# A GRU with a quantised layer behind it: another order for the last seven steps, and another way to write the last two

## The chip, the cores and the metric

The kernel runs on one core of a Trainium2 chip. The metric is device time in microseconds (us), lower is better. TensorE (PE) multiplies, VectorE (DVE), ScalarE (ACT) and GpSimd (POOL) do the rest, SyncE (SP) issues nearly all DMAs. TensorE's granted clock has two levels, 2.4 GHz (1.00 in the tables) and 1.2 GHz (0.50).

## The reference

Input `x` is 64 sequences of 64 steps of 512 numbers; `cond` (64 x 512) is the first state.

```python
def cell(h, x):                                   # scanned over the 64 steps
    gi = x @ W_ih + b_ih;  gh = h @ W_hh + b_hh   # 512 -> 3 x 512
    r = sigmoid(i_r + h_r);  z = sigmoid(i_z + h_z)
    n = tanh(i_n + r * h_n)
    return (1 - z) * n + z * h
# h of every step, token by token:
scale = max(max|h|, 1e-7) / 127
q = clip(round(h / scale), -128, 127)             # int8
ffn = (q @ weight.T) * scale * w_scale + bias     # to float16
out = x + ffn
```

## The kernel before

A step's state is held as 128 partitions x 256 columns: the lower 64 partitions are the batch with the first half of the 512 features, the upper 64 the batch with the second half. Two steps make a pair; a trip of the loop is four steps (two pairs); trips 0, 1 and 15 are written out, 2 to 14 are a hardware loop. Steps are numbered 0 to 63, pairs 0 to 31 (`LAST` is 31).

A step on TensorE, in the order written (`body` in the tensor block): it waits for `hT`, multiplies it with `W_hh` into `ps_rz` and `ps_n` (`h_products`: 16 pieces of 512 columns, 16 of 256), then does filling work, waits for h, transposes it (`transpose_h`), and does a last bit of filling. VectorE adds the input's part `gi` to `ps_rz`, ScalarE takes the sigmoid, VectorE makes the argument of the tanh, ScalarE takes it, POOL gives `z*h` and `1-z`, VectorE makes h, and ScalarE copies the transposed h to `hT`.

The filling work is of three kinds. *gi* (`gi_matmuls`): x of a pair times `W_ih`, 12 products of 128x512 in each of three banks (`ps_gi_rz0`, `ps_gi_rz1`, `ps_gi_n`), 36 a pair, made one pair ahead; here each product is called a piece. VectorE takes a bank out (`take_gi`), and only then may the next pair write it. *FFN* (`ffn_products`): four matmuls of 128x512 for a pair two behind. *The small transpose* (`transpose_inv`): 1/scale, spread over 128 columns by VectorE (`invert`, `inv_wide`), is turned to lie along the tokens of `hT`, as the quantising (`quantize`) works on `hT`, whose tokens lie along the columns.

Behind the FFN, VectorE scales (`scale_acc`), POOL adds the bias and x (`finish_y`), and SP stores (`store_y`). SP's queue is in order: load x two pairs ahead, load x by tokens for the pair before (`load_x_tok`), store. At the end, behind step 63, VectorE quantises step 62 and 63 through `hT` (`quantize_last`), TensorE multiplies them together in two halves of the columns, VectorE scales and adds each half, and SP issues four stores. Each engine runs its instructions in the order written; semaphores join them.

The lines that matter in a profile of this kernel: L538 and L545 are the products with `W_hh`, L517 is gi, L562 the FFN, L554 the small transpose, L525 the transposes of h, L298 the copy to `hT`, L449 the add to `ps_rz`, L473 the op that makes h, L363 to L369 maximum and scale, L376 and L379 the inverse, L408 to L417 the quantising, L637 and L492 to L498 the end.

## Time and profile before

| | |
|---|---|
| median of 3 runs | 694.3 us (692.35 to 695.38) |
| the profiled execution: time, span | 697.99 us, 696.2 us |
| mean granted clock of TensorE | 0.982 |
| busy: TensorE, VectorE, POOL, ScalarE | 97%, 67%, 27%, 16% of the span |
| share of the chain that ended last | TensorE 92%, SP's queue 3%, DMA 2% |

The shares are means over the whole span; what happens at the end is seen only by reading the last 90 us by themselves. Times of rows are counted from the span's start.

### The profile page before, as it was taken

What the parts mean: (1) busy time and instruction counts of PE and PEld (TensorE: products, weight loads), DVE (VectorE), ACT (ScalarE), POOL (GpSimd) and SP (SyncE); (2) the same over time, 40 slices, a digit from 0 to 9 for tenths busy, and PEclk for the clock granted to TensorE, in tenths of its full rate; (3) what the DMA queues carried; (4) which work ended last, traced back from release to release, by engine and by line L of the source; (5) the groups of instructions that cost most, each with busy time, mean ns of one, the idle gap of its engine ahead of it and who ended that gap; (6) DMA issues with size and microseconds to landing.
All of it is one profiled execution on the core that took longest, in us unless ns stands there. A gap on an engine that the chain in (4) does not pass through costs nothing.

```text
span 696.2 us, 10329 instructions
## 1 busy us (share of the span) xinstructions
PE 675.4 (97%) x3504; PEld 379.7 (55%) x3504; DVE 469.8 (67%) x1081; ACT 113.0 (16%) x239; POOL 187.3 (27%) x228
## 2 busy tenths in 40 slices
PE   8899999999999999999999999999999999999883
PEld 5555555565565565555555555556556555555421
DVE  5656776766676666676676677666667666667646
ACT  6111111111111111111111111111111111111100
POOL 1211331223232223233132233222323223323203
PEclk9999999999999999999999999999999999999976
DMA  9700101111101111100111110111110111110012
GB/s 296 266 6 0 37 11 47 46 45 45 44 6 41 45 45 45 45 16 29 45 45 45 45 30 15 45 45 45 45 45 7 38 45 45 45 45 22 9 31 60
DMA packets 19709, 33.34 MB, mean 48 GB/s; under 512 B 3056, under 2 KB 4720, under 8 KB 19696
## 3 DMA queue, kind: packets, MB, share of 16 engines
q1 hardware_dynamic: 19552, 32.91, 16.6%
q10 hardware_dynamic: 144, 0.26, 0.1%
q8 instruction: 7, 0.11, 0.1%
q14 instruction: 6, 0.05, 0.0%
HBM read 24.77 MB, written 8.39 MB: 48 GB/s over the span
## 4 chain that ended last, share of the span: by engine, by line
PE 92%; SPq 3%; DMA 2%; DVE 1%; POOL 1%; issue 1%; ACT 0%; POOLq 0%; ACTq 0%
PE ps_rz L538 33%; PE ps_gi_rz L517 25%; PE ps_n L545 15%; PE ps_gi_n L517 12%; PE ps_ffn L562 4%; PE ps_hT L525 2%; DMA fbias_row<-ffn_bias 1%; PE ps_tok L554 1%; SPq L202 1%; SPq L221 1%; DMA x_tok<-x 0%; SPq L211 0%; SPq L215 0%; SPq L218 0%; DVE y_tok L498 0%
## 5 line engine op out<-in xcount | busy, mean ns | idle before, releaser
L538 PE MATMUL ps_rz<-whh,hT 128*64 128x512 f32 x1024 | 238.4, 608 | 1.0 <-ACT hT L298 1.0
L538 PEld LDWEIGHTS ps_rz<-whh,hT 128*64 128x64 f32 x1024 | 68.9, 139 | 137.7 <-issue 114.1
L275 POOL TENSOR_TENSOR zh<-rz,h 128x256 f32<-128x256 f32 x64 | 47.0, 734 | 358.9 <-ACT rz L316 348.3
L449 DVE TENSOR_TENSOR ps_rz<-ps_rz,gi 128x512 f32<-128x512 f32 x64 | 44.8, 700 | 133.1 <-PE ps_rz L538 133.1
L545 PE MATMUL ps_n<-whh,hT 128*64 128x256 f32 x1024 | 121.4, 379 | 0.0
L545 PEld LDWEIGHTS ps_n<-whh,hT 128*64 128x64 f32 x1024 | 73.5, 137 | 64.3 <-issue 36.6
L517 PE MATMUL ps_gi_rz<-wih_hi,x_hi 128*128 128x512 f32 x240 | 102.4, 427 | 2.1 <-POOL x_lo L258 2.1
L517 PE MATMUL ps_gi_rz<-wih_lo,x_hi 128*128 128x512 f32 x240 | 94.6, 394 | 0.0
L517 PE MATMUL ps_gi_rz<-wih_hi,x_lo 128*128 128x512 f32 x240 | 94.3, 393 | 0.0
L355 DVE TENSOR_TENSOR gi<-ps_gi_rz,bias_rzn 64x512 f32<-64x512 f32 x124 | 85.4, 689 | 10.4 <-PE ps_gi_rz L517 8.5
L316 ACT ACTIVATE rz<-ps_rz 128x512 f32<-128x512 f32 x64 | 38.2, 597 | 292.6 <-DVE ps_rz L449 292.6
L258 POOL TENSOR_TENSOR x_lo<-x_raw,x_hi 128x512 fp32r<-128x512 f32 x31 | 39.5, 1273 | 131.4 <-ACT x_hi L293 131.4
L355 DVE TENSOR_TENSOR gi<-ps_gi_n,bias_rzn 64x256 f32<-64x256 f32 x128 | 54.0, 422 | 23.1 <-PE ps_gi_n L517 18.3
L517 PEld LDWEIGHTS ps_gi_rz<-wih_hi,x_hi 128*128 128x128 f32 x240 | 46.9, 195 | 20.3 <-issue 14.4
L517 PE MATMUL ps_gi_n<-wih_hi,x_hi 128*128 128x512 f32 x124 | 56.8, 458 | 0.0
L298 ACT ACTIVATE hT<-ps_hT 128x256 f32<-128x256 f32 x65 | 24.9, 383 | 161.7 <-PE ps_hT L525 161.7
L517 PEld LDWEIGHTS ps_gi_rz<-wih_lo,x_hi 128*128 128x128 f32 x240 | 45.3, 189 | 9.7
L517 PE MATMUL ps_gi_n<-wih_lo,x_hi 128*128 128x512 f32 x124 | 48.9, 394 | 0.0
L517 PEld LDWEIGHTS ps_gi_rz<-wih_hi,x_lo 128*128 128x128 f32 x240 | 45.5, 190 | 5.9
L517 PE MATMUL ps_gi_n<-wih_hi,x_lo 128*128 128x512 f32 x124 | 48.3, 390 | 0.0
L320 ACT ACTIVATE ps_n<-ps_n 128x256 f32<-128x256 f32 x64 | 23.6, 368 | 112.4 <-DVE ps_n L461 112.4
L161 POOL TENSOR_TENSOR ffn<-acc_scaled,fbias_row 128x512 f16<-128x512 f32 x31 | 40.1, 1293 | 3.9 <-DVE acc_scaled L425 3.9
(83 smaller groups left out, 602.9 us busy)
## 6 DMA issues: line engine op xcount, KB each, us to landing
x_raw<-x_cols SPq DMA_DIRECT2D x32, 256.0 KB, 2.7
x_tok<-x SPq DMA_DIRECT2D x64, 128.0 KB, 2.8
out<-y_tok SPq DMA_DIRECT2D x62, 128.0 KB, 2.3
wih<-W_ih SPq DMA_DIRECT2D x11, 256.0 KB, 5.5
whh<-W_hh SPq DMA_DIRECT2D x4, 512.0 KB, 8.6
whh<-W_hh SPq DMA_DIRECT2D x4, 256.0 KB, 10.4
bias_rzn<-b_ih SPq DMA_DIRECT2D x2, 192.0 KB, 6.2
bias_hh<-b_hh SPq DMA_DIRECT2D x2, 192.0 KB, 6.7
```

Source lines behind the costliest of these rows:

```text
L161: eng.tensor_tensor(ffn16[:], acc_scaled[:], fbias_row[:], ALU.add).then_inc(ffn16_ready, 1)
L258: pool.tensor_tensor(x_lo[:, s], x_raw[:, s], x_hi[:, s].bitcast(F32), ALU.subtract).then_inc(x_lo_ready, 1)
L275: pool.tensor_tensor(zh[:], rz[:, HALF:RZ], h[:, s % 2], ALU.mult).then_inc(zh_ready, 1)
L298: act.activation(hT[:, slot].rearrange("p k b -> p (k b)"), ps_hT[:, 0:2 * P], ACT.Copy).then_inc(hT_ready, 1)
L316: act.activation(rz[:], ps_rz[:], ACT.Sigmoid).then_inc(rz_ready, 1)
L320: act.activation(gate, gate, ACT.Tanh).then_inc(n_ready, 1)
L355: last = dve.tensor_tensor(gi[rows, ps, t2, cols], src, bias_rzn[rows, cols], ALU.add)
L449: dve.tensor_tensor(ps_rz[:], ps_rz[:], gi[:, ps, t2, 0:RZ], ALU.add).then_inc(rz_pre_ready, 1)
L517: last = pe.matmul(gi_bank(p, i)[:], xs[:, ps, k], ws[:, k, cols], start=(k == 0 and part == 0), stop=(k == K - 1 and part == 2))
L538: last = pe.matmul(ps_rz[half * B:(half + 1) * B, :], hT[:, slot, 2 * j + kh], whh[:, k, half * RZ:(half + 1) * RZ], start=(i == 0), stop= ...
L545: last = pe.matmul(ps_n[half * B:(half + 1) * B, 0:HALF], hT[:, slot, 2 * j + kh], whh[:, k, N0 + half * HALF:N0 + (half + 1) * HALF], sta ...
L562: last = pe.matmul(ps_ffn[:], q[:, 2 * j + kh], ffn_w[:, k], start=(i == 0), stop=(i == K - 1))
```

## The change

Four things change.

1. **gi of the last two pairs.** Its 72 pieces stood in steps 57 (21), 58 (15), 59 (21) and 60 (15). They now stand in 57 to 61: 15, 15, 15, 12, 15, of which the last three of each step stand behind the transposes of h. To follow this, VectorE's takes of the banks move to steps 59 to 62.
2. **Matmuls on ones.** `keep_clock` multiplies a tile of ones into a bank that is free by then. Nothing reads the result. There are 28 of them: 4, 2 and 3 in step 62, 4 + 12 behind step 63's work, 3 among the last transposes.
3. **The last two steps are quantised one by one, with the batch on partitions** (`tail_step`): VectorE takes the maximum of h, joins the two halves of the partitions, scales, clips and rounds h itself, and TensorE transposes the rounded values (`transpose_tail_q`), ScalarE copies them (`copy_qT`) and eight matmuls of 64x256 follow (`tail_products`). Step 62 is done inside step 63, its output by ScalarE and POOL; step 63 behind its h, its output by VectorE. No `inv_wide`, no small transpose and no x by tokens is needed for them; x, w_scale and bias are loaded in that layout by eight loads at the head of trip 1. Pair 30's output moves to the very end, VectorE adding the bias, POOL adding x, SP and ScalarE each storing a half.
4. **Trip 14 is written out too**, so that the steps can differ; the loop runs trips 2 to 13.

First place: TensorE in step 62, from the small transpose of step 61 on. Before (`ps_tok<-ident,inv_wide` is the small transpose, `ps_ffn` the FFN):

```order
L554 MATMUL ps_tok<-ident,inv_wide 128x128 [waits inv_wide_ready]
L525 MATMUL ps_hT<-ident,h 128x128 [waits h_ready]
L525 MATMUL ps_hT<-ident,h 128x128
L538 MATMUL ps_rz<-whh,hT 64x512 [waits hT_ready]
L538 MATMUL ps_rz<-whh,hT 64x512 x7
L545 MATMUL ps_n<-whh,hT 64x256 x8
L562 MATMUL ps_ffn<-ffn_w,q 128x512 [waits acc_scaled_ready,q_ready]
L562 MATMUL ps_ffn<-ffn_w,q 128x512 x3
L554 MATMUL ps_tok<-ident,inv_wide 128x128 [waits inv_wide_ready]
```

And now, from the FFN of step 62 into the products of step 63 (`warm` is the tile of ones):

```order
L647 MATMUL ps_ffn<-ffn_w,q 128x512 [waits acc_scaled_ready,q_ready]
L647 MATMUL ps_ffn<-ffn_w,q 128x512 x3
L654 MATMUL ps_gi_rz0<-warm 128x512 [waits gi_used0]
L654 MATMUL ps_gi_rz0<-warm 128x512 x3
L639 MATMUL ps_tok<-ident,inv_wide 128x128 [waits inv_wide_ready]
L654 MATMUL ps_gi_rz0<-warm 128x512 x2
L610 MATMUL ps_hT<-ident,h 128x128 [waits h_ready]
L610 MATMUL ps_hT<-ident,h 128x128
L654 MATMUL ps_gi_rz0<-warm 128x512 x3
L623 MATMUL ps_rz<-whh,hT 64x512 [waits hT_ready]
L623 MATMUL ps_rz<-whh,hT 64x512 x7
```

Step 62's FFN is now followed by four matmuls on ones, the small transpose and two more, and three stand between the transposes of h and the products. In step 61, where nothing but the small transpose stood, there are now 12 gi pieces between the products and the transposes of h; on TensorE it begins so:

```order
L639 MATMUL ps_tok<-ident,inv_wide 128x128 [waits inv_wide_ready]
L602 MATMUL ps_gi_rz1<-wih_hi,x_hi 128x512
L602 MATMUL ps_gi_rz1<-wih_hi,x_lo 128x512
L602 MATMUL ps_gi_rz1<-wih_lo,x_hi 128x512
L602 MATMUL ps_gi_n<-wih_hi,x_hi 128x512 [waits x_lo_ready,gi_used2]
L602 MATMUL ps_gi_n<-wih_hi,x_lo 128x512
L602 MATMUL ps_gi_n<-wih_lo,x_hi 128x512
L602 MATMUL ps_gi_n<-wih_hi,x_hi 128x512
```

The three pieces in `ps_gi_rz1` end pair 31's second bank; behind them stand nine in the third, of which the first four are shown.

Second place: TensorE behind the products of step 63, to the end. Before (`ps_gi_rz0<-ident,inv_wide` is step 63's small transpose, `q` the quantised pair):

```order
L562 MATMUL ps_ffn<-ffn_w,q 128x512 [waits acc_scaled_ready,q_ready]
L562 MATMUL ps_ffn<-ffn_w,q 128x512 x3
L554 MATMUL ps_tok<-ident,inv_wide 128x128 [waits inv_wide_ready]
L525 MATMUL ps_hT<-ident,h 128x128 [waits h_ready]
L525 MATMUL ps_hT<-ident,h 128x128
L554 MATMUL ps_gi_rz0<-ident,inv_wide 128x128 [waits inv_wide_ready]
L637 MATMUL ps_rz<-ffn_w,q 128x256 [waits q_ready]
L637 MATMUL ps_rz<-ffn_w,q 128x256 x3
L637 MATMUL ps_n<-ffn_w,q 128x256 x4
```

Now:

```order
L660 MATMUL ps_gi_rz1<-ident,tail_rounded 128x128 [waits tail_rounded_ready,gi_used1]
L660 MATMUL ps_gi_rz1<-ident,tail_rounded 128x128
L647 MATMUL ps_ffn<-ffn_w,q 128x512 [waits acc_scaled_ready,q_ready]
L647 MATMUL ps_ffn<-ffn_w,q 128x512 x3
L668 MATMUL ps_gi_n<-ffn_w,tail_qT 64x256 [waits tail_qT_ready,gi_used2]
L668 MATMUL ps_gi_n<-ffn_w,tail_qT 64x256 x7
L654 MATMUL ps_gi_rz0<-warm 128x512 x16
L660 MATMUL ps_hT<-ident,tail_rounded 128x128 [waits tail_rounded_ready,hT_ready]
L660 MATMUL ps_hT<-ident,tail_rounded 128x128
L654 MATMUL ps_gi_rz0<-warm 128x512 x3
L668 MATMUL ps_rz<-ffn_w,tail_qT 64x256 [waits tail_qT_ready,tail_rounded_ready]
L668 MATMUL ps_rz<-ffn_w,tail_qT 64x256 x7
```

The rounded values of the h that step 62 made are transposed and multiplied while step 63 still runs, 16 matmuls on ones follow, and the rounded values of the last h come behind them.

Third place: VectorE between the h that ends step 62 and the add to `ps_rz` of step 63. Before:

```order
L473 TENSOR_TENSOR h<-ps_n,zh 128x256 [waits zh_ready,omz_n_ready]
L425 SCALAR_TENSOR_TENSOR acc_scaled<-ps_ffn,scale,wscale_row 128x512 [waits ffn16_ready,ffn_done]
L408 TENSOR_TENSOR scaled<-hT,ps_tok 128x4x64 [waits rounded_ready,inv_cols_done]
L408 TENSOR_TENSOR scaled<-hT,ps_tok 128x4x64
L413 TENSOR_SCALAR rounded<-scaled 128x512 [waits scaled_ready]
L417 TENSOR_SCALAR q<-rounded 128x512 [waits ffn_done,rounded_ready]
L449 TENSOR_TENSOR ps_rz<-ps_rz,gi 128x512 [waits gi_used1,gi_used0,rz_done]
```

Now, from the second of pair 30's two `scaled` ops on:

```order
L481 TENSOR_TENSOR scaled<-hT,ps_tok 128x4x64
L486 TENSOR_SCALAR rounded<-scaled 128x512 [waits scaled_ready]
L490 TENSOR_SCALAR q<-rounded 128x512 [waits ffn_done,rounded_ready]
L498 SCALAR_TENSOR_TENSOR acc_scaled<-ps_ffn,scale,wscale_row 128x512 [waits ffn16_ready,ffn_done]
L452 TENSOR_REDUCE tail_absmax<-h 128x1 [waits h_ready]
L456 TENSOR_SCALAR tail_other<-tail_absmax 64x1 [waits tail_absmax_ready]
L456 TENSOR_SCALAR tail_other<-tail_absmax 64x1
L459 TENSOR_SCALAR tail_scale<-tail_absmax,tail_other 128x1 [waits tail_other_ready]
L462 RECIPROCAL tail_inv<-tail_scale 128x1 [waits tail_scale_ready]
L467 TENSOR_SCALAR tail_clipped<-h,tail_inv 128x256 [waits tail_inv_ready]
L470 TENSOR_SCALAR tail_rounded<-tail_clipped 128x256 [waits tail_clipped_ready]
L537 TENSOR_TENSOR ps_rz<-ps_rz,gi 128x512 [waits gi_used1,gi_used0,rz_done]
```

The scaling of pair 29 has gone from ahead of pair 30's quantising to behind it, and the whole of `tail_step` for step 62's h has come in ahead of the add to `ps_rz`.

The diff, without declarations:

```diff
-    with eng.Fori(FILL, TRIPS - 1) as trip:
+    with eng.Fori(FILL, TRIPS - 2) as trip:
         body(trip)
-    body(TRIPS - 1)
+    for trip in range(TRIPS - 2, TRIPS):
+        body(trip)
...
+        if isinstance(trip, int) and trip == 1:
+            for half, rows in enumerate(HEADS):
+                cols = slice(half * HALF, (half + 1) * HALF)
+                sp.dma_start(wscale_half[rows], w_scale[cols].rearrange("n a -> a n").broadcast_to([B, HALF])
+                             ).then_inc(halves_loaded, 16)
+                sp.dma_start(fbias_half[rows], ffn_bias[cols].rearrange("(a n) -> a n", a=1
+                                                                        ).broadcast_to([B, HALF])
+                             ).then_inc(halves_loaded, 16)
+                for i in range(2):
+                    sp.dma_start(tail_x[rows, i], x_steps[T - 2 + i, :, cols]).then_inc(tail_x_loaded, 16)
...
+    for i, semaphore in enumerate((tail0_y_ready, tail1_y_ready)):
+        sp.wait_ge(semaphore, 1)
+        for half in ((0, 1) if i == 0 else (0,)):
+            sp.dma_start(out_steps[T - 2 + i, :, half * HALF:(half + 1) * HALF], tail_y[HEADS[half], i]
+                         ).then_inc(tail_stored, 16)
+    sp.wait_ge(last_y_ready, 1)
+    sp.dma_start(out_steps[T - 4], y_tok[0:B, 0]).then_inc(tail_stored, 16)
...
+    pool.wait_ge(tail_acc_ready, 1)
+    pool.tensor_tensor(tail_scaled[:], tail_acc[:], wscale_half[:], ALU.mult).then_inc(tail_scaled_ready, 1)
+    pool.wait_ge(tail_scaled_ready, 1)
+    pool.tensor_tensor(tail_ffn16[:, 0], tail_scaled[:], fbias_half[:], ALU.add).then_inc(tail0_ffn16_ready, 1)
+    pool.wait_ge(tail0_ffn16_ready, 1)
+    pool.tensor_tensor(tail_y[:, 0], tail_x[:, 0], tail_ffn16[:, 0], ALU.add).then_inc(tail0_y_ready, 1)
...
+    pool.tensor_tensor(y_tok[:, 0], x_tok[:, 0], ffn16[:], ALU.add).then_inc(last_y_ready, 1)
...
+    def copy_qT(i, bank_):
+        act.wait_ge(tail_qT_done, i + 1)
+        act.activation(tail_qT[:, i].rearrange("p j n -> p (j n)"), bank_[:, 0:HALF], ACT.Copy, bias=-MAGIC
+                       ).then_inc(tail_qT_ready, 1)
...
+            if is_step(t, T - 1):
+                copy_qT(0, ps_gi[1])
             act.wait_ge(n_pre_ready, t + 1)
             act.activation(gate, gate, ACT.Tanh).then_inc(n_ready, 1)
+            if is_step(t, T - 1):
+                act.wait_ge(tail_ffn_done, 1)
+                act.activation(tail_acc[:], ps_gi[2][:, 0:HALF], ACT.Copy, scale=tail_scale[:, 0]
+                               ).then_inc(tail_acc_ready, 1)
+                act.wait_ge(tail_x_loaded, 64)
+                act.wait_ge(scaled_ready, LAST)
+                act.activation(ps_tok[:, HALF:], tail_x[:, 1], ACT.Copy).then_inc(tail_x1_ready, 1)
+                copy_qT(1, ps_hT)
+                act.wait_ge(tail1_y_ready, 1)
+                act.dma_start(out_steps[T - 1, :, HALF:], tail_y[HEADS[1], 1]).then_inc(tail_stored, 16)
+                act.wait_ge(last_y_ready, 1)
+                act.dma_start(out_steps[T - 3], y_tok[B:P, 0]).then_inc(tail_stored, 16)
+                continue
...
+    def tail_step(i):
+        buf = (T - 1 + i) % 2
+        dve.wait_ge(h_ready, T - 1 + i)
+        dve.tensor_reduce(tail_absmax[:, i], h[:, buf], AXIS_X, ALU.max, apply_absolute_value=True
+                          ).then_inc(tail_absmax_ready, 1)
+        dve.wait_ge(tail_absmax_ready, i + 1)
+        for own in range(2):
+            dve.tensor_scalar(tail_other[HEADS[own], i], tail_absmax[HEADS[1 - own], i], EPS, None, ALU.max
+                              ).then_inc(tail_other_ready, 1)
+        dve.wait_ge(tail_other_ready, 2 * i + 2)
+        dve.tensor_scalar(tail_scale[:, i], tail_absmax[:, i], tail_other[:, i], 1.0 / QMAX, ALU.max, ALU.mult
+                          ).then_inc(tail_scale_ready, 1)
+        dve.wait_ge(tail_scale_ready, i + 1)
+        dve.reciprocal(tail_inv[:, i], tail_scale[:, i]).then_inc(tail_inv_ready, 1)
+        dve.wait_ge(tail_inv_ready, i + 1)
+        clipped = tail_clipped[:] if i == 0 else ps_rz[:, HALF:]
+        if i == 1:
+            dve.wait_ge(rz_ready, T)
+        dve.tensor_scalar(clipped, h[:, buf], tail_inv[:, i], 127.0, ALU.mult, ALU.min
+                          ).then_inc(tail_clipped_ready, 1)
+        dve.wait_ge(tail_clipped_ready, i + 1)
+        dve.tensor_scalar(tail_rounded[:, i], clipped, -128.0, MAGIC, ALU.max, ALU.add
+                          ).then_inc(tail_rounded_ready, 1)
...
+            elif is_step(t, T - 2):
+                take_gi(LAST, 1, 1)
+                take_gi(LAST, 1, 2)
+                quantize(LAST - 2, 1)
+            elif is_step(t, T - 1):
+                quantize(LAST - 1, 0)
+                scale_acc(LAST - 2, 1)
+                tail_step(0)
...
+    tail_step(1)
+    dve.wait_ge(ffn_done, LAST)
+    dve.wait_ge(y_ready, LAST - 1)
+    dve.scalar_tensor_tensor(ps_ffn[:], ps_ffn[:], scale[:, 0], wscale_row[:], ALU.mult, ALU.mult
+                             ).then_inc(last_acc_ready, 1)
+    dve.wait_ge(last_acc_ready, 1)
+    dve.tensor_tensor(ffn16[:], ps_ffn[:], fbias_row[:], ALU.add).then_inc(last_ffn16_ready, 1)
+    dve.wait_ge(halves_loaded, 64)
+    dve.wait_ge(tail_ffn_done, 2)
+    dve.scalar_tensor_tensor(ps_rz[:, 0:HALF], ps_rz[:, 0:HALF], tail_scale[:, 1], wscale_half[:],
+                             ALU.mult, ALU.mult).then_inc(tail1_acc_ready, 1)
+    dve.wait_ge(tail1_acc_ready, 1)
+    dve.tensor_tensor(tail_ffn16[:, 1], ps_rz[:, 0:HALF], fbias_half[:], ALU.add).then_inc(tail1_ffn16_ready, 1)
+    dve.wait_ge(tail1_ffn16_ready, 1)
+    dve.wait_ge(tail_x1_ready, 1)
+    dve.tensor_tensor(tail_y[:, 1], ps_tok[:, HALF:], tail_ffn16[:, 1], ALU.add).then_inc(tail1_y_ready, 1)
...
+    def keep_clock(n):
+        for _ in range(n):
+            pe.matmul(ps_gi[0][:], warm[:, 0:P], warm[:], start=True, stop=True)
+    def transpose_tail_q(i, bank_):
+        pe.wait_ge(tail_rounded_ready, i + 1)
+        for j in range(2):
+            last = pe.transpose(bank_[:, j * P:(j + 1) * P], tail_rounded[:, i, j * P:(j + 1) * P], ident[:])
+        last.then_inc(tail_qT_done, 1)
+    def tail_products(i, bank_):
+        pe.wait_ge(tail_qT_ready, i + 1)
+        for n, (j, kh, k) in enumerate(chunks):
+            for half in range(2):
+                last = pe.matmul(bank_[half * B:(half + 1) * B, 0:HALF], tail_qT[:, i, j, kh * B:(kh + 1) * B],
+                                 ffn_w[:, k, half * HALF:(half + 1) * HALF], start=(n == 0), stop=(n == K - 1))
+        last.then_inc(tail_ffn_done, 1)
+    def late_fill(t):
+        if t == T - 7:
+            transpose_inv(LAST - 4, LAST - 4, ps_tok)
+            gi_matmuls(LAST - 1, 0, 0, range(K))
...
+        elif t == T - 3:
+            transpose_inv(LAST - 2, LAST - 2, ps_tok)
+            gi_matmuls(LAST, 1, 1, range(3, K))
+            gi_matmuls(LAST, 1, 2, range(K - 1))
+        elif t == T - 2:
+            ffn_products(LAST - 2)
+            pe.wait_ge(gi_used[0], PAIRS)
+            keep_clock(4)
+            transpose_inv(LAST - 1, LAST - 1, ps_tok)
+            keep_clock(2)
+        else:
+            pe.wait_ge(gi_used[1], PAIRS)
+            transpose_tail_q(0, ps_gi[1])
+            ffn_products(LAST - 1)
+            pe.wait_ge(gi_used[2], PAIRS)
+            tail_products(0, ps_gi[2])
+            keep_clock(4)
...
+        else:
+            keep_clock(3)
...
+    keep_clock(12)
+    pe.wait_ge(hT_ready, T)
+    transpose_tail_q(1, ps_hT)
+    keep_clock(3)
+    pe.wait_ge(tail_rounded_ready, 2)
+    tail_products(1, ps_rz)
```

## Rows read from the trace of the kernel before

**Rows 1.** TensorE by stretch: length, busy (instructions), granted clock, DMA share, GB/s.

```profile
652.00:656.00 4.00, 4.00 (x20) 1.00 0.00 0
...
658.00:660.00 2.00, 0.33 (x3) 1.00 0.00 0
...
674.00:676.00 2.00, 2.00 (x6) 0.50 0.00 0
```

**Rows 2.** The chain that ended last, from 660: start us, us, what.

```profile
662.02 6.14 PE ps_rz L538 x16
...
673.67 5.38 PE ps_rz L538 x16
```

**Rows 3.** Timeline, TensorE, products of steps 57, 59, 60: start, length, instructions.

```profile
611.38 3.65 PE L538 MATMUL ps_rz<-whh,hT 128*64 128x512 f32 x16
...
632.03 3.65 PE L538 MATMUL ps_rz<-whh,hT 128*64 128x512 f32 x16
...
642.62 1.94 PE L538 MATMUL ps_rz<-whh,hT 128*64 128x512 f32 x8
```

**Rows 4.** Timeline, all engines, steps 61 to 63.

```profile
652.69 1.94 PE L538 MATMUL ps_rz<-whh,hT 128*64 128x512 f32 x8
...
656.17 1.90 PE L545 MATMUL ps_n<-whh,hT 128*64 128x256 f32 x16
...
660.38 0.42 DVE L473 TENSOR_TENSOR h<-ps_n,zh 128x256 f32<-128x256 f32 x1
...
672.69 0.44 PE L525 MATMUL ps_hT<-ident,h 128*128 128x128 f32 x2 [0.48 <-DVE h L473]
...
673.23 0.38 ACT L298 ACTIVATE hT<-ps_hT 128x256 f32<-128x256 f32 x1 [1.52 <-PE ps_hT L525]
...
683.32 0.42 DVE L473 TENSOR_TENSOR h<-ps_n,zh 128x256 f32<-128x256 f32 x1
```

**Rows 5.** Timeline, TensorE, starts of steps 2 and 3.

```profile
44.48 3.65 PE L538 MATMUL ps_rz<-whh,hT 128*64 128x512 f32 x16
...
53.73 3.65 PE L538 MATMUL ps_rz<-whh,hT 128*64 128x512 f32 x16
```

**Rows 6.** Timeline, VectorE, steps 61 and 63.

```profile
652.79 1.73 DVE L355 TENSOR_TENSOR gi<-ps_gi_n,bias_rzn 64x256 f32<-64x256 f32 x4 [0.63 <-PE ps_gi_n L517]
...
656.39 0.70 DVE L449 TENSOR_TENSOR ps_rz<-ps_rz,gi 128x512 f32<-128x512 f32 x1 [1.08 <-PE ps_rz L538]
...
672.56 0.74 DVE L425 SCALAR_TENSOR_TENSOR acc_scaled<-ps_ffn,scale,wscale_row 128x512 f32<-128x512 f32 x1
...
673.21 0.74 DVE L408 TENSOR_TENSOR scaled<-hT,ps_tok 128x256 f32<-128x256 f32 x2
...
674.45 0.43 DVE L417 TENSOR_SCALAR q<-rounded 128x512 bf16<-128x512 f32 x1
```

**Rows 7.** Timeline, behind the last products.

```profile
681.60 1.26 POOL L161 TENSOR_TENSOR ffn<-acc_scaled,fbias_row 128x512 f16<-128x512 f32 x1
...
682.25 0.69 DVE L379 TENSOR_SCALAR inv_wide<-ones,inv 64x128 f32<-64x128 f32 x1
...
683.78 0.42 DVE L363 TENSOR_REDUCE absmax<-h 128x1 f32<-128x256 f32 x1
...
684.86 0.29 DVE L379 TENSOR_SCALAR inv_wide<-ones,inv 64x128 f32<-64x128 f32 x1
...
690.73 0.47 DVE L492 SCALAR_TENSOR_TENSOR tail_acc<-ps_n,scale,wscale_row 128x256 f32<-128x256 f32 x1
...
691.70 0.42 DVE L498 TENSOR_TENSOR y_tok<-x_tok,tail_ffn 128x256 f32<-128x256 f32 x1
...
691.73 2.52 SPq L240 DMA_DIRECT2D out<-y_tok  x4
```

**Rows 8.** The chain that ended last, in step 0.

```profile
19.89 9.41 DMA fbias_row<-ffn_bias
```

**Rows 9.** Page, part 2: DMA rate in 40 slices of the span.

```profile
GB/s 296 266 6 0 37 11 47 46 45 45 44 6 41 45 45 45 45 16 29 45 45 45 45 30 15 45 45 45 45 45 7 38 45 45 45 45 22 9 31 60
```

More of the change, by code:

```diff
@@ L132, in gru_int8_kernel, with is_step @@
         WARM = 9
-        def is_last(trip):
-            return isinstance(trip, int) and trip == TRIPS - 1
+        def is_step(t, which):
+            return isinstance(t, int) and t == which
+        HEADS = [slice(0, B), slice(B, P)]
         def is_pair(p):
@@ L442, in body @@
                         scale_acc(pair - 2, ps)
-                        if is_last(trip) and s == BODY - 1:
-                            quantize(LAST - 1, 0)
                     dve.wait_ge(rz_done, t + 1)
@@ L464, in body @@
                         invert(pair - 1, 1 - ps, slice(0, P), t - 1, pair - 1)
-                    elif is_last(trip) and s == BODY - 1:
-                        invert(LAST, 1, slice(0, B), T - 2, LAST)
                     dve.wait_ge(n_ready, t + 1)
@@ new lines, in later_fill @@
+            def later_fill(t):
+                if t == T - 7:
+                    gi_matmuls(LAST - 1, 0, 1, range(1))
+                elif t == T - 6:
+                    gi_matmuls(LAST - 1, 0, 2, range(1, 2))
+                elif t == T - 5:
+                    gi_matmuls(LAST, 1, 0, range(2, 3))
+                elif t == T - 4:
+                    gi_matmuls(LAST, 1, 1, range(2, 3))
+                elif t == T - 3:
+                    gi_matmuls(LAST, 1, 2, range(K - 1, K))
+                else:
+                    keep_clock(3)
@@ L608, in body @@
                         gi_matmuls(2, 0, 1, range(K - 2))
+                    elif isinstance(t, int) and t > T - 8:
+                        late_fill(t)
                     elif t2 == 0:
@@ L632, in _ @@
             steps(pe, body)
-            transpose_inv(LAST, LAST + 1, ps_gi[0])
-            pe.wait_ge(q_ready, LAST + 2)
-            for side, acc in enumerate((ps_rz, ps_n)):
-                for i, (j, kh, k) in enumerate(chunks):
-                    last = pe.matmul(acc[:, 0:HALF], q[:, 2 * j + kh], ffn_w[:, k, side * HALF:(side + 1) * HALF],
-                                     start=(i == 0), stop=(i == K - 1))
-                last.then_inc(tail_ffn_done[side], 1)
+            keep_clock(12)
[4 more added lines that the diff above has]
+            tail_products(1, ps_rz)
 def kernel(x, cond_2048, L0_cond_W_ih, L0_cond_W_hh, L0_cond_b_ih, L0_cond_b_hh,
```

119 lines of the change are left out of this document (61 added, 58 removed).

## The prediction

> **What bounds the kernel now.** I read the granted clock by stretch first, then the chain that ended last, then the instructions in time at the end. Up to step 60 TensorE has no gap and the clock is full, 2.4 GHz [rows 1]. A step there lasts from one set of hidden-state products to the next: 10.59 us for odd step 59, 10.07 for even step 60, and 20.65 for 57 and 58 together, so the same two lengths again [rows 3, 4]. Odd steps carry 18 gi pieces between the products and the transposes of h, even ones 12 and the four FFN matmuls; both carry 3 more gi pieces behind the transposes. After step 60 no gi is left. In step 61 TensorE is busy 0.33 of 2 us before its transposes [rows 1], and in step 62 the clock is at its lower level, 1.2 GHz: the 16 pieces of `ps_rz` take 6.14 us in step 62 and 5.38 in step 63 [rows 2], against 3.65 in step 57 [rows 3]. Behind the last h, which ends at 683.74 [rows 4], there are 12.46 us to the end of the span, 696.2, in which VectorE is the chain and the stores are issued one after the other [rows 7].
>
> So there are three places: uneven steps with TensorE the bound, two steps at the low clock, and a serial end. The end is the sum of small pieces, not one wait.
>
> **What a step costs when it is not TensorE's.** Step 2, near the start, has just the fill that the change gives to most late steps: 12 gi pieces, then 3 behind the transposes. It took 53.73 - 44.48 = 9.25 us [rows 5]. Step 61 of before, with no fill at all, took 662.02 - 652.69 = 9.33, with slow transposes [rows 2, 4]. So 9.25 is about the length of the chain of products, VectorE, tanh, h, transposes, copy; twelve pieces fit in its wait. From 10.59 - 9.25 six gi pieces (with a small transpose) cost 1.34, 0.22 each; from 10.07 - 9.25 the four FFN matmuls cost 0.82, 0.20 each. A matmul on ones has the shape of an FFN matmul, so I price it at 0.20 to 0.22.
>
> **Steps 57 to 63.** The same 72 gi pieces are issued, 15 to a step, but for step 60 with 12. Nothing is removed.
> - 57, 59 and 61 have 12 + 3 and the small transpose: 9.25 each. Step 58 keeps its 12 + 4 FFN + 3: 10.06. Step 60 has 9 + 4 FFN + 3: 10.07 - 3 x 0.22 = 9.40.
> - 62 has four FFN matmuls, four and two on ones, and a small transpose: 10 x 0.21 is 2.1, under the 2.7 of 12 gi pieces, so all of it lies in the wait for h; three more on ones stand where three gi pieces stood. With the clock kept: 9.25.
> - 63, from its products to h, goes as step 61: 660.80 - 652.69 = 8.11 [rows 4].
>
> Sum: 3 x 9.25 + 10.06 + 9.40 + 9.25 + 8.11 = 64.57. Before, the same stretch was 683.74 - 611.38 = 72.36 [rows 3, 4]. **Gain 7.8**, of which 3.15 from spreading gi and 4.36 from the clock in steps 62 and 63.
>
> VectorE must carry this. The tightest places are the tops of 62 and 63, as every addition there stands ahead of the add to `ps_rz` on which the step hangs. In 62 the gi_n takes end 1.83 us behind the start of the products (654.52 against 652.69, if they start as in step 61), then the quantising, 673.21 to 674.88, 1.67: together 3.50, and the add started 3.70 behind the products [rows 4, 6]. It fits by 0.2. In 63 quantising 1.67, scaling 0.74, and the first new quantising (about 2.0) make 4.4, from the end of h; products start 1.22 behind h and the add 3.70 later: 4.9 [rows 2, 4, 6]. It fits by 0.5. I cost both at nothing; if the cover is gone the overrun comes on the step one to one, 0.5 us at most. ScalarE's new copy in step 63 lies between the sigmoid and the tanh, and the tanh waits for VectorE in any case. POOL passes from pair 29's adds to step 62's half output; nobody but the store waits for it.
>
> **The end.** From h on, in order, all from [rows 4, 7]:
> - Maximum, other half, scale, reciprocal: 1.12 before (from 683.74 to the next op's start, 684.86), one small op more, 0.2. Clip and round with one side in PSUM, each as the add that makes h, 0.46 with its gap: together **2.2**.
> - TensorE must be free by then. From the start of the n products: the products 1.9, transposes 0.4, FFN 0.8, eight products for step 62's output, 16 matmuls on ones 3.3. Sixteen n pieces of 256 columns take 1.90, 0.12 each; eight would take 0.95 in turn and 0.48 if the two halves overlap. Sum 6.9 to 7.4, against 4.63 + 2.2 = 6.83 for the rounded values. TensorE is late by 0.1 to 0.6; no row shows these products, the n pieces are nearest, and I take **0.2**.
> - Transposes and copy: 672.69 to 673.67 before, **0.98**. Eight products with their end: 0.5 to 1.2, I take **0.7**. The last three VectorE ops, 690.73 to 692.12: **1.39**.
> - Two stores on SP at 2.52 / 4 = 0.63 each, while ScalarE issues the other two, then 1.95 from the last issue's end (694.25) to 696.2: **3.21**.
>
> The output of steps 60 and 61 must be ready by then: VectorE scales and adds it (0.75 each) behind the rounding, POOL's full-width add is about 1.26, so it comes at 5.0 behind h, ahead of the last half output at 5.47. Its cover is 0.5 us. Sum 8.68 against 12.46: **gain 3.8**. What goes is inv_wide, its transposes, the second quantising through hT, the cold products, the wait for x_tok and two of four store issues.
>
> Here a rule matters. The one-input `inv_wide` op took 0.69, ending with POOL's 1.26 us add, where its twin took 0.29 on POOL's idle time [rows 7]. POOL will work through the last quantising too, with pair 29's second add and three half-width ops (0.63 each by halving 1.26). If VectorE's three small ops were held each time, that adds up to 3 x 0.63 = 1.9, and nothing if one-element ops are not held. The maximum at 683.78 ran beside POOL's add in 0.42, not held; I take nothing.
> The Trainium skill, "SBUF — State Buffer", section on SBUF's two separate sides, says that VectorE in a two-port mode, or with two SBUF inputs, and GpSimd lock one port pair for a whole instruction and the loser blocks. The 0.69 agrees; whether a one-element op counts no row shows, and if it does the end is later by the 1.9 of the sentence above.
>
> **The start and the loop.** Eight loads go into SP's queue at the head of trip 1, ahead of a load of x that waits for POOL's split of an earlier x anyway. Step 0's POOL work hangs on `fbias_row`, which took 9.41 us to land [rows 8]. The eight loads are 0.5 MB behind it; sharing evenly at the 280 GB/s of the first slices [rows 9] they would cost 1.9, in order nothing. I take **0.2**. One trip more is unrolled; the written-out last trip begins with step 60, at 642.62, 10.59 behind step 59 as always [rows 3], so nothing.
>
> **Sum.** -7.8 - 3.8 + 0.2 = -11.4. On the profiled execution that is a span of 696.2 - 11.4 = 684.8 and a time of 697.99 - 11.4 = 686.6; the median of the runs lies 3.7 below that execution, so 694.3 - 11.4 = 682.9.
>
> **Rivals.**
> - *TensorE or a load late* (0.13): products in turn 0.5, TensorE late 0.4 more, a cover of VectorE overrun 0.5, the start 1.5 more. Two to three us together: 685 to 686. For it: the covers are 0.2 to 0.5 us.
> - *Small ops held by POOL* (0.07): the 1.9 above, 684.8. For it: `inv_wide`. Against: the maximum that was not held. It is the lock of the Trainium skill's page above, read for one-element ops.
> - *Spreading gives nothing* (0.05): another engine holds the odd steps at their length. 3.15 lost: 686.0. Against: step 2 at 9.25.
> - *The clock falls once more in step 62* (0.07): the 4.4 of steps 62 and 63 stay lost, and 16 matmuls on ones at half speed are 3.3 longer in front of the last transposes: 682.9 + 7.7 = 690.6. For it: a gap stays, since the small transpose waits for `inv_wide`. Against: the rows at full clock with TensorE always busy.
> - *Slower: the clock is low from step 61 to the end* (0.03). The matmuls on ones stand in order ahead of what counts. At half speed two steps lose 3.6 + 1.9 each in their products (11.0), 2.1 in step 62's fill, 5.0 in what stands between step 63's products and the last transposes, 0.9 in the rest: 19.0, so 701.9. It is slower than before once 60% of this comes. Against: clock 1.00 wherever the waits are filled [rows 1].
> - Better than forecast by over 2 us: 0.03.
>
> **Numbers.** The forecast, 680.9 to 684.9, has 0.62. A measurement of this kernel tells about 0.5% (3.5 us) from no change. Faster by more: forecast, the first three rivals, the better case and a little of the clock's, 0.92. Same: most of the clock's, 0.05. Slower 0.03. The range, 680.5 to 687.5, takes in the forecast and the first three rivals, 0.87, as the sum has several small bounds that may come together.
>
> **What would show it.** Clock 1.00 from 611 to the last products; products 9.25 apart but for step 58; `ps_rz` pieces 3.6 in both last steps; the last h near 676; some 8.7 from there to the end. Wrong would be: a clock below 1 in steps 62 or 63, the add to `ps_rz` starting over 3.75 us behind its products, the last transposes over 0.6 us behind the rounding, POOL's full-width add ending behind the half output, or step 0 later.

## The result, and the profile after

| | before | after |
|---|---|---|
| median of the four runs of each, us (range) | 694.07 (692.35 to 695.38) | 686.15 (684.86 to 687.94) |
| profiled execution: time / span, us | 697.99 / 696.2 | 685.41 / 683.6 |
| its mean granted clock | 0.982 | 1.0 |
| last seven steps, 57 to 63, from step 57's products to the last h | 72.36 | 64.55 |
| from the last h to the end of the span | 12.46 | 9.31 |

The ratio of the medians is 0.9883, 95% interval 0.9857 to 0.9909: 7.9 us less, faster, where 682.9 (11.4 less) was forecast. The time lies in the upper part of the range of 680.5 to 687.5.

The timeline of the kernel after, TensorE, the products of steps 57, 58, 61, 62 and 63 and then VectorE's last h (start, length, engine, line, tile, instructions):

```profile
609.74 3.65 PE L623 MATMUL ps_rz<-whh,hT 128*64 128x512 f32 x16
618.98 3.65 PE L623 MATMUL ps_rz<-whh,hT 128*64 128x512 f32 x16
...
647.75 3.65 PE L623 MATMUL ps_rz<-whh,hT 128*64 128x512 f32 x16
656.99 3.65 PE L623 MATMUL ps_rz<-whh,hT 128*64 128x512 f32 x16
666.18 3.65 PE L623 MATMUL ps_rz<-whh,hT 128*64 128x512 f32 x16
...
673.87 0.42 DVE L560 TENSOR_TENSOR h<-ps_n,zh 128x256 f32<-128x256 f32 x1
```

The products of steps 62 and 63 take 3.65 us, where before they took 6.14 and 5.38 [rows 2]. The odd steps 57 and 61 are 9.24 long, where step 59 was 10.59 [rows 3]. From 609.74 to the end of h, 674.29, is 64.55.

The difference of the two spans, 12.6, falls into three parts: 7.81 in the last seven steps, 3.15 behind the last h, and 1.64 in which step 57 already starts earlier (611.38 against 609.74), though the change adds work to the start and takes none from it. The last part comes from steps 0 and 1. TensorE by stretch (length, busy, granted clock, DMA share, GB/s), first before, then after:

```profile
30.00:32.00 2.00, 0.10 (x1) 1.00 0.00 0
32.00:34.00 2.00, 2.00 (x7) 0.55 0.40 147
34.00:36.00 2.00, 2.00 (x7) 0.60 0.36 115
```

```profile
30.00:32.00 2.00, 0.19 (x1) 1.00 0.32 72
32.00:34.00 2.00, 2.00 (x10) 1.00 0.61 176
34.00:36.00 2.00, 2.00 (x12) 1.00 0.30 87
```

Both wait at 30 to 32 us. Behind the wait the clock was near its lower level, 1.2 GHz, in this execution of before (0.55 and 0.60), and at 2.4 GHz in this one of after.

The end of the kernel after, all engines (an "out" row on SPq or ACTq is the issue of a store):

```profile
674.33 0.42 DVE L452 TENSOR_REDUCE tail_absmax<-h 128x1 f32<-128x256 f32 x1
674.79 0.33 DVE L456 TENSOR_SCALAR tail_other<-tail_absmax 64x1 f32<-64x1 f32 x2
674.88 0.73 POOL L320 TENSOR_TENSOR tail_scaled<-tail_acc,wscale_half 128x256 f32<-128x256 f32 x1
...
675.15 0.21 DVE L459 TENSOR_SCALAR tail_scale<-tail_absmax,tail_other 128x1 f32<-128x1 f32 x1
675.40 0.16 DVE L462 RECIPROCAL tail_inv<-tail_scale 128x1 f32<-128x1 f32 x1
675.60 0.49 DVE L467 TENSOR_SCALAR ps_rz<-h,tail_inv 128x256 f32<-128x256 f32 x1
...
676.12 0.42 DVE L470 TENSOR_SCALAR tail_rounded<-ps_rz 128x256 f32<-128x256 f32 x1
...
676.74 0.38 PE L660 MATMUL ps_hT<-ident,tail_rounded 128*128 128x128 f32 x2
...
677.70 0.63 PE L668 MATMUL ps_rz<-ffn_w,tail_qT 128*64 128x256 bf16 x8
678.01 1.15 POOL L328 TENSOR_TENSOR y_tok<-x_tok,ffn 128x512 f32<-128x512 f32 x1 [0.85 <-DVE ffn L575]
...
679.43 0.42 DVE L584 TENSOR_TENSOR tail_y<-ps_tok,tail_ffn 128x256 f32<-128x256 f32 x1
679.88 0.55 ACTq L384 DMA_DIRECT2D out<-tail_y  x1
680.39 0.60 SPq L273 DMA_DIRECT2D out<-y_tok  x1
680.47 0.79 ACTq L386 DMA_DIRECT2D out<-y_tok  x1
```

The two `inv_wide` ops of before [rows 7] and what hung on them are gone from this chain. The last half output ends at 679.85, 5.56 behind h. ScalarE then issues two stores in turn, until 681.26, and 2.34 later the span ends.

### The profile page after: what moved, and what is told of

Same layout as the page of the kernel before. It is cut to its first block, busy times and chain, and to the rows that moved or that the text cites. A ratio compares the mean times of both kernels' runs of the same rounds, so it can differ in the third digit from the quotient of the medians.

```text
span 683.6 us, 10322 instructions
## 1 busy us (share of the span) xinstructions
PE 671.5 (98%) x3509; PEld 379.6 (56%) x3540; DVE 467.5 (68%) x1077; ACT 114.3 (17%) x242; POOL 188.3 (28%) x230
## 4 chain that ended last, share of the span: by engine, by line
PE 94%; SPq 3%; DMA 1%; issue 1%; DVE 1%; POOL 0%; ACT 0%; POOLq 0%; DVEq 0%
PE ps_rz L623 33%; PE ps_gi_rz L602 25%; PE ps_n L630 16%; PE ps_gi_n L602 12%; PE ps_ffn L647 4%; PE ps_hT L610 2%; DMA fbias_row<-ffn_bias 1%; PE ps_tok L639 1%; SPq L225 1%; PE ps_gi_rz L654 1%; SPq L244 1%; SPq L234 0%; SPq L238 0%; SPq L241 0%; POOL x_lo L291 0%
## 5 line engine op out<-in xcount | busy, mean ns | idle before, releaser
L623 PE MATMUL ps_rz<-whh,hT 128*64 128x512 f32 x1024 | 233.8, 598 | 0.0
L543 DVE TENSOR_TENSOR ps_n<-ps_n,bias_hh 128x256 f32<-128x256 f32 x64 | 27.7, 433 | 17.4 <-PE ps_n L630 16.0
```

The source lines that it names most:

```text
L543: dve.tensor_tensor(gate, ps_n[:, 0:HALF], bias_hn[:], ALU.add).then_inc(hn_b_ready, 1)
L623: last = pe.matmul(ps_rz[half * B:(half + 1) * B, :], hT[:, slot, 2 * j + kh], whh[:, k, half * RZ:(half + 1) * RZ], start=(i == 0), stop= ...
```

## The experiments

What was open was not whether the change works but where 3.5 us of the forecast gain went, and what the matmuls on ones give. Two theories. First, that the clock is a draw, something that comes out differently from one execution of the same program to the next: TensorE loses it in some executions behind each long wait, the profiled execution of before was a bad draw, and the forecast took its whole loss off a median that doesn't hold it. Against it, that the change costs something which the profiled execution doesn't show, so that the loss returns elsewhere. Every median stands against the kernel before, timed beside it: 695.33 (692.22 to 699.46) beside the first four experiments, 693.76 (691.76 to 699.31) beside the next four kernels, 694.25 (692.0 to 698.87) beside the last two.

### The kernel before once more

No edit.

> The kernel before once more, unchanged, with the span and clock of every run. The traces of before and after differ by 12.6 us, the medians by 7.9. Theory A (the execution that was profiled first was an unlucky draw of the clock): the moments at which TensorE's clock falls and returns in steps 61 to 63, and in step 0, differ from run to run; the runs spread over 692 to 698 us with mean clocks of 0.980 to 0.988, slower where the clock is lower, and in the new trace the ps_rz products of steps 62 and 63 together differ from the 11.5 us of the first trace by over 1 us, or step 0 to 2 does, while the stretch from step 57 to step 61 and the 12.5 us behind the last h stay within 0.3 us. Theory B (a trace always costs some 3 us in this kernel): products of 11.5 us again, and the profiled execution 3 us above the other runs at the same clock.

Measured: 696.15 us median (693.66 to 699.36, 12 runs), ratio 1.0016 (0.9990 to 1.0042). Over these and the other runs of before the time follows the run's mean clock: 698.0 to 699.5 at 0.982, 696.5 to 697.7 at 0.984, 694.7 to 695.7 at 0.986, 691.8 to 692.9 at 0.992. The profiled execution (695.63, clock 0.986), timeline of step 1's products, those of steps 62 and 63, and the last h (the x10 of the first row are the first ten of step 1's products):

```profile
33.81 2.37 PE L538 MATMUL ps_rz<-whh,hT 128*64 128x512 f32 x10
...
660.35 5.35 PE L538 MATMUL ps_rz<-whh,hT 128*64 128x512 f32 x16 [0.47 <-ACT hT L298]
671.19 5.34 PE L538 MATMUL ps_rz<-whh,hT 128*64 128x512 f32 x16 [0.53 <-ACT hT L298]
...
680.84 0.42 DVE L473 TENSOR_TENSOR h<-ps_n,zh 128x256 f32<-128x256 f32 x1
```

Here step 1 starts at 33.81, with clock 1.00 at 32 to 36 us (34.90 in the first trace), and the last two steps' products take 10.7 instead of 11.5. The same program thus shows 71.31 us from step 57 to h once and 72.36 once. Against this trace the change gains 10.2 in span: 6.8 in the last seven steps, 3.2 at the end, 0.2 at the start. That a trace always costs some 3 us is ruled out: this profiled execution lies under the median of its own runs. The first trace was a bad draw; with a profile of this execution the same sum would have been about 1 us smaller in the last steps.

### The changed kernel without the matmuls on ones

Only these are left out; the output doesn't depend on them.

```diff
-                for _ in range(n):
+                for _ in range(0 * n):
```

> The changed kernel without the 28 matmuls on ones, else the same. Theory A (the ones keep the clock, and the clock is about half of the gain): the clock falls in the waits of step 62 or right behind, step 63's ps_rz products take about 5.4 us instead of 3.6 and the end some 0.5 to 1.5 us longer: 1.5 to 4 us over the changed kernel, 687.5 to 690. Rival (the gi pieces in step 61 already keep the clock, the ones are idle cover): step 63's products 3.6 us, time within 0.5 us of the changed kernel, 686, or 0.2 less, since the 16 ones stand 0.2 us over the rounding.

Measured: 686.94 us (685.9 to 687.99, 4 runs), ratio 0.9875 (0.9835 to 0.9915). TensorE in the wait of step 62, by stretch:

```profile
664.00:666.00 2.00, 0.63 (x3) 1.00 0.00 0
```

The engine is mostly idle there, yet the clock stays up and the products of step 63 take 3.65 in this execution too. So one execution without the ones lost nothing in step 63, and 4.36 us of gain could not hang on them. The loss of 1.5 to 4 us, expected if the ones keep the clock, did not come: against the kernel before, the ratio is no higher than the 0.9883 of the changed kernel itself.

### The kernel before with matmuls on ones alone

Eleven behind the work of step 61's wait and 4 and 2 in the waits of 62 and 63, three more behind each transpose of h; gi, the quantising and the stores as before.

```diff
                             pe.wait_ge(gi_used[0], PAIRS)
+                            keep_clock(4)
...
+                            keep_clock(2)
...
+                            if is_last(trip) and s == 1:
+                                pe.wait_ge(gi_used[0], PAIRS)
+                                keep_clock(11)
...
+                    elif is_last(trip) and s in (1, 2, 3):
+                        keep_clock(3)
```

> The kernel before with matmuls on ones in the waits of steps 61, 62 and 63 (11 + 3, 4 + 2 + 3, 4 + 2 + 3) and nothing else of the change: gi stays where it was, the end too. Theory A: both ps_rz products at 3.6 us, steps 62 and 63 at 9.3 and 8.4, so 4 us less than the first trace of before in that stretch, span 691 to 692, and against the median of before 2 to 4 us less, with runs that spread less. Rival (low clock there hides behind other waits): no more than 1 us less.

Measured: 692.9 us (691.7 to 694.68, 10 runs), ratio 0.9961 (0.9937 to 0.9985): 2.4 less. Its profiled execution, products of steps 62 and 63:

```profile
662.34 3.65 PE L538 MATMUL ps_rz<-whh,hT 128*64 128x512 f32 x16
671.52 3.65 PE L538 MATMUL ps_rz<-whh,hT 128*64 128x512 f32 x16
```

Both run at the full clock, as meant. But the fastest run, 691.7, is hardly below the fastest of before (692.2): the ones move the longest executions down and leave the shortest. This is what a lost draw looks like, and it prices the last steps' clock at 2.4 us of median (1.0 to 4.4 by the interval), where one trace had 4.4. The profiled execution, 694.26, is one of the three longest of the ten. It lost the clock at the start instead: 0.64 at 32 to 34 us and 0.51 at 34 to 36, with step 1's products at 35.40 and step 57's at 611.84.

### The kernel before with gi spread alone

Steps 57 to 61 take the fill of the change; no matmuls on ones, the old end.

```diff
-            with eng.Fori(FILL, TRIPS - 1) as trip:
+            with eng.Fori(FILL, TRIPS - 2) as trip:
+                body(trip)
+            for trip in range(TRIPS - 2, TRIPS):
...
+                    elif isinstance(t, int) and T - 8 < t < T - 2:
+                        late_fill(t)
```

> The kernel before with the gi of the last two pairs spread over steps 57 to 61 and nothing else of the change (no ones, the old end). Theory A: steps 57, 59, 61 at 9.25, 58 at 10.1, 60 at 9.4: 3.15 us less up to the end of step 61; step 62's products at 3.6 us since step 61 is filled, and the clock falls only behind step 62: 5 to 6 us less than the first trace, 3 to 5.5 us less than the median of before. Rival (all the gain of the spreading comes by the clock): steps 57 and 59 stay at 10.6.

Measured: 690.87 us (689.96 to 692.37, 6 runs), ratio 0.9922 (0.9891 to 0.9952): 4.5 less. Products of steps 62 and 63, then TensorE by stretch:

```profile
658.78 3.65 PE L552 MATMUL ps_rz<-whh,hT 128*64 128x512 f32 x16
667.92 5.35 PE L552 MATMUL ps_rz<-whh,hT 128*64 128x512 f32 x16 [0.53 <-ACT hT L299]
```

```profile
664.00:668.00 4.00, 1.97 (x11) 1.00 0.00 0
668.00:672.00 4.00, 4.00 (x12) 0.57 0.00 0
```

Steps 57 to 61 take 9.24, 10.08, 9.26, 9.41 and 9.24 us, those of the full change to 0.02. With gi in step 61 there is no long wait ahead of step 62, and its clock is kept with no ones at all, as it is in both executions of the changed kernel without the ones; step 63, behind the wait of 62, lost it here. So what holds step 62's clock is gi in step 61.

### The changed kernel once more, with and without the ones

The second has the edit of the first experiment without ones.

> The changed kernel once more, unchanged, beside the same kernel without the ones on the same chip. Theory A: its end no longer depends on the clock's draw, so what is left of the spread is the start (step 0's wait): runs 684.8 to 688, mean clock 0.997 to 1.000, the slower ones at 0.997 with a stretch of low clock behind step 0 and none behind step 57. Median about 686, ratio to the kernel before 0.986 to 0.988, as its runs here lie at 692 to 699.

> The changed kernel without the 28 matmuls on ones, more runs of it. Theory A (the ones guard against a draw that is seldom lost): median 0.3 to 1.2 us over the changed kernel, the fastest runs as fast as its fastest or 0.2 us faster, as 16 ones stand in front of the last transposes, and a tail of runs at clock 0.991 to 0.994 that are 1 to 2 us longer. Theory of the prediction (the ones are worth most of 4.4 us): median 3 us or more over the changed kernel. Rival (the ones do nothing): within 0.2 us.

Measured: with ones 686.65 us (685.18 to 689.35, 6 runs), ratio 0.9897 (0.9861 to 0.9933); without 687.76 (686.34 to 689.98, 6 runs), ratio 0.9911 (0.9876 to 0.9946). Without, by stretch and in the timeline:

```profile
664.00:666.00 2.00, 0.74 (x3) 0.93 0.00 0
666.00:670.00 4.00, 3.81 (x12) 0.61 0.00 0
```

```profile
666.19 5.10 PE L623 MATMUL ps_rz<-whh,hT 128*64 128x512 f32 x16 [0.53 <-ACT hT L349]
```

This time the draw was lost in step 63: 5.10 instead of 3.65, 1.45 us. So the ones are worth 0 to 1.5 us in an execution. The medians don't separate the two: without the ones 1.1 more here, with intervals that overlap, and nothing more in the first pair of ratios (0.9875 without, 0.9883 with).

The six runs of the changed kernel here fall into 685.2 to 685.5 (clock 0.998 to 1.0) and 687.9 to 689.4 (0.997). It still loses something in half of its executions.

### The stores of steps 60 and 61 ahead of step 63's halves

On ScalarE and SP the store of `y_tok`, ready at 679.16, is issued before the store of the last half, ready at 679.85.

```diff
+                if i == 1:
+                    sp.wait_ge(last_y_ready, 1)
+                    sp.dma_start(out_steps[T - 4], y_tok[0:B, 0]).then_inc(tail_stored, 16)
...
-            sp.wait_ge(last_y_ready, 1)
-            sp.dma_start(out_steps[T - 4], y_tok[0:B, 0]).then_inc(tail_stored, 16)
...
+                        act.wait_ge(last_y_ready, 1)
+                        act.dma_start(out_steps[T - 3], y_tok[B:P, 0]).then_inc(tail_stored, 16)
                         act.wait_ge(tail1_y_ready, 1)
                         act.dma_start(out_steps[T - 1, :, HALF:], tail_y[HEADS[1], 1]).then_inc(tail_stored, 16)
-                        act.wait_ge(last_y_ready, 1)
-                        act.dma_start(out_steps[T - 3], y_tok[B:P, 0]).then_inc(tail_stored, 16)
```

> The changed kernel with the last stores in another order: steps 60 and 61, ready at 679.16 in the trace of after, go out ahead of step 63's halves, ready at 679.85, on SP and on ScalarE's queue. In that trace the last issue ended at 681.26, the second of ScalarE, and the span 2.3 us later. If the end hangs on that second issue, the last issue now ends at about 680.5 and the span is 0.6 to 1.0 us shorter: 685.2 in the median. If the landing of the last transfer sets it whatever the order, or the half of step 63 waits behind the issue of the other, no change within 0.3 us.

Measured: 685.14 us (683.99 to 687.62, 6 runs), ratio 0.9876 (0.9841 to 0.9911). The last issues:

```profile
678.84 0.55 ACTq L385 DMA_DIRECT2D out<-y_tok  x1
679.52 0.47 SPq L273 DMA_DIRECT2D out<-tail_y  x1
679.53 0.71 ACTq L387 DMA_DIRECT2D out<-tail_y  x1
```

On each queue only one issue stands behind the last half now, and from the last h to the end it is 8.56 instead of 9.31. The 0.75 is the cost of the order in the change, read from one trace of each; the medians (685.14 and 686.65) have intervals that overlap.

### That, and the start's wait moved

GpSimd's wait for the feed-forward constants stood ahead of step 0, VectorE's at the end of step 0. Both now stand at the end of step 3; the first use is in step 5. VectorE's part of the edit is left out here.

```diff
-            pool.wait_ge(ffn_consts_loaded, 32)
...
+                    if isinstance(t, int) and t == 3:
+                        pool.wait_ge(ffn_consts_loaded, 32)
```

> As the store order, and POOL and VectorE no longer wait for the FFN's constants in step 0 but in step 3, where these are first needed a step later. In the trace of after, POOL's z*h in step 0 started at 29.33 with the landing of the bias row, with the sigmoid done at 27.2, and TensorE stood 2 us at 30 to 32. If that wait is what holds step 0 and what lets the clock fall behind it, step 1's products start at 31.2 to 31.6 instead of 33.6, the clock stays at 1.00 from 20 on in all runs, and the time is 2 to 3 us below the store order alone: 682.5 to 683.5, with a spread under 1 us. Rival (x_lo or the copy to hT is late next): under 1 us.

Measured: 683.04 us (682.52 to 683.23, 6 runs), ratio 0.9837 (0.9805 to 0.9869). In the timelines GpSimd's first `zh` and the first of step 1's products, here and then in the changed kernel:

```profile
27.43 0.73 POOL L308 TENSOR_TENSOR zh<-rz,h 128x256 f32<-128x256 f32 x1 [8.43 <-ACT rz L369]
...
31.72 3.22 PE L626 MATMUL ps_rz<-whh,hT 128*64 128x512 f32 x14
```

```profile
29.33 0.73 POOL L308 TENSOR_TENSOR zh<-rz,h 128x256 f32<-128x256 f32 x1 [10.70 <-DMA fbias_row<-ffn_bias]
...
33.59 1.08 PE L623 MATMUL ps_rz<-whh,hT 128*64 128x512 f32 x4
```

The wait for `fbias_row` cost 1.9 us. This kernel beats both: its longest run, 683.23, is under the shortest with the store order alone (683.99) and under the changed kernel's (685.18). Against before it is 10.7 us less, and its six runs lie within 0.7 us.

### The start's wait moved, in each kernel alone

The same edit, in the kernel before and in the changed kernel with its own store order.

> The kernel before, with GpSimd's and VectorE's wait for the feed-forward constants moved from step 0 to step 3, nothing else. Theory A (part of the spread of the kernel before is the clock that TensorE is granted in steps 0 and 1, after its wait for that row): TensorE waits no more at 30 to 32 us, step 1's products start near 31.9 in every execution, the median falls by 2 to 3 us against the kernel before and the runs lie closer together (4 us or less between the fastest and the slowest). Rival (the spread comes from the last steps alone, the start costs the same in all runs): the median falls by the 1.9 us of the wait and the runs stay 6 to 7 us apart.

> The changed kernel with the same move of the wait from step 0 to step 3, and its stores in their own order. Against the kernel before, theory A: 3.5 to 4 us less than the changed kernel alone has in its median, some 683.8 to 684.5, with runs within 1.5 us, since both places that can lose the clock (steps 0 and 1, step 63) are covered. Rival: 1.9 less in the median and the runs as far apart as the changed kernel's own, 3 to 4 us.

Measured: in before 692.75 us (690.18 to 694.14, 12 runs), ratio 0.9967 (0.9942 to 0.9991); in the changed kernel 683.65 (683.2 to 684.09, 6 runs), ratio 0.9828 (0.9795 to 0.9861). The changed kernel's runs draw together to 0.9 us. The shortest is 1.7 below the shortest beside the prediction (684.86), about the 1.9 of the wait alone. The kernel before keeps 4 of its 6.9 us of spread; its last steps still lose the clock, as in the profiled execution:

```profile
658.54 5.16 PE L540 MATMUL ps_rz<-whh,hT 128*64 128x512 f32 x16 [0.47 <-ACT hT L299]
669.20 3.65 PE L540 MATMUL ps_rz<-whh,hT 128*64 128x512 f32 x16 [0.53 <-ACT hT L299]
```

Here step 62 lost it and step 63 didn't, though nothing in the last steps differs from before. Both spreads came as the first theory has them (4 or less for before, under 1.5 for the changed kernel). The medians did not quite: the changed kernel's, 683.65, is 2.5 and 3.0 below its two earlier ones, where 3.5 to 4 was expected, and that of before fell by 1.5 (0.6 to 4.0 by the interval), which holds the rival's 1.9 as well as the expected 2 to 3. So what the start's clock alone is worth in a median these runs don't resolve. The move also takes away the wait itself, whose end differs from execution to execution: `fbias_row` took 8.62 to 10.22 us in the nine traces that wait for it. A late row and a lost clock are not told apart by the spreads; only the lower mean clock of the longer runs (0.997) speaks for the clock.

## Why the prediction was right, and where it was too large

**Steps 57 to 63: right, to 0.02 us.** 64.57 was forecast and 64.55 measured. The price of a step without TensorE as its bound (9.25, from step 2) held at 9.24 to 9.26, and step 58 was 10.10 for 10.06, step 60 9.41 for 9.40, step 62 9.19 for 9.25, step 63 to h 8.11 for 8.11. The prediction's "3.15 from spreading gi" is a slip that its sum doesn't use: its own terms leave 72.36 - 64.57 - 4.36 = 3.43 up to the end of step 61, and 3.39 came, 3.30 of it in steps 57 to 60.

**VectorE's covers: right that they cost nothing, but step 62 had none left.** In step 62 the last quantising and the add on which the step hangs:

```profile
660.33 0.43 DVE L490 TENSOR_SCALAR q<-rounded 128x512 bf16<-128x512 f32 x1
660.69 0.70 DVE L537 TENSOR_TENSOR ps_rz<-ps_rz,gi 128x512 f32<-128x512 f32 x1
```

The add starts 3.70 behind the products (656.99), as in a loop step. But VectorE came to it without a gap: the gi_n takes ended 2.06 behind the products (659.05), where 1.83 was forecast, and that used up the cover of 0.2. In step 63 VectorE was idle for 0.68 us before it, where 0.5 was forecast.

**The end: 8.68 forecast, 9.31 measured.** Rounded values 2.25 behind h (2.2 forecast), TensorE 0.20 late (676.74 against 676.54; 0.2 forecast), the last half output at 5.56 (5.47 forecast), `y_tok` ahead of it by 0.69. The eight products took 0.63, next to the lower bound of 0.5. The term that was mis-sized is the last one, 3.21 for the stores: the prediction let SP issue two at 0.63 and took 1.95 for the landing. In fact ScalarE was last, with 0.55 and 0.79, and the landing took 2.34. That is 1.41 from y to the last issue's end for 1.26, and 0.39 more in the landing; with the 0.09 by which the half output came later it makes the 0.63. Reordering gave 0.75 back.

**Small ops beside GpSimd: right not to charge them.** The two one-element ops of `tail_other` (0.33 together), `tail_scale` (0.21) and the reciprocal (0.16) ran while GpSimd worked from 674.88 to 675.61. All four took the same (0.148 each, 0.214, 0.164) in step 63's first quantising, around 668, where GpSimd has no instruction. The lock of the Trainium skill's "SBUF — State Buffer", section on SBUF's two separate sides, was not met by a one-element op in any of these rows.

**The start: 0.2 forecast, nothing measured.** `fbias_row` took 9.42 us to land, 9.41 before [rows 8], with the eight loads issued behind it. In the other traces that wait for it, it took 8.62 to 10.22 with the loads and 8.73 to 9.64 without.

**The clock: right in its place; which filling holds it was left open.** The prediction gave 4.36 to steps 62 and 63 with their waits filled, by gi in step 61 and by ones in step 62, and did not divide it. Step 62 is kept by gi in step 61 (3.65 in all three executions with gi there and no ones). The ones guard step 63: of the changed kernel without them one execution lost 1.45 there and another nothing.

**The sum: here the forecast became too low.** On profiled executions the forecast was 686.6 and 685.41 was measured, 1.2 less: 1.64 at the start and 0.2 of loads that cost nothing, against 0.63 at the end. The 1.64 was luck: nothing in the prediction says that the profiled execution of after would start earlier, and without it this sum would have been 0.4 too low. The error was in the last line, "the median of the runs lies 3.7 below that execution, so 694.3 - 11.4 = 682.9". It takes off the median what was read from one execution. Of the 11.4, 4.36 is clock that this one execution lost, and a median execution had not lost all of it: the second trace of before lost 1 us less there, and the ones alone gave 2.4 in the median. So part of the same loss was removed twice, once with the 3.7 and once with the 11.4. How the 3.7 divides between the last steps and the start no run shows. The profiled execution of after lies 0.7 below its own median: 3.7 + 0.7 - 1.2 is the 3.2 by which the forecast was too low.

That the range held is partly luck as well. Its upper part was kept for TensorE, a load or a cover being late together. None of these came, and it was the end's 0.63 and the spread from execution to execution that used it.

What the terms give without any draw is the 3.30 of the spread and the 3.15 of the end, 6.45. The shortest runs of each kernel, 692.35 and 684.86 with the prediction, 691.76 and 685.18 beside the second four experiments, differ by 7.5 and 6.6. The rest of each median's difference is put down to how often each kernel loses its clock: before in steps 0 and 1, 62 and 63, after in steps 0 and 1. This is argued and not shown run by run, as few of the executions have a trace. The start of after kept its clock in all five profiled executions that still have the wait, and that of before in one of four. In the wait at 30 to 32 us TensorE stood still for 2.08 to 2.33 us in the three that lost the clock and for 1.36 to 2.00 in five of the six that kept it, but for 2.75 in the sixth, so the length of the wait alone doesn't settle it, and the cause stays open. The runs of after at 687 to 689, which are gone once the wait is moved, point to a loss there too, but none of these was profiled, and their distance from the shortest, 2 to 4 us, is mostly more than the 1.1 to 2.5 by which step 57 starts later in the traces that lost the clock at the start.

## What to carry to other kernels

Before a gain that is read from one profiled execution is taken off a median, ask how far that execution lies from the median and whether the reason is among the things that the change removes: here lengths of instructions and waits carried over, the loss of clock only as often as it happens. Real work moved into a wait held the clock there as well as matmuls on ones did and shortened the steps besides; once that work was there, the ones beside it earned at most 1.5 us, in the one wait that had no work left for it. The last issue on a DMA queue is a term of its own: give the store that is ready first its place ahead, and look for waits in the first step, which are paid in every run.
